# A graph-attention and top-2 expert kernel: the first expert tiles come from the fullest expert, and are loaded before the last rows are scattered

**Trace summary.** One profiled execution on the slowest core, in us unless ns is written; L12 is line 12 of the kernel. 1 busy time (PEld: TensorE's weight loads), 2 busy tenths in 40 slices (PEclk: granted clock), 3 DMA queues, 4 the chain that ended last, 5 costly groups with the idle time before them and its releaser, 6 DMA issues.

```text
span 865.6 us, 23790 instructions
## 1 busy us (share of the span) xinstructions
PE 682.9 (79%) x6837; PEld 567.6 (66%) x6838; DVE 671.9 (78%) x2419; ACT 553.0 (64%) x1043; POOL 548.6 (63%) x552
## 2 busy tenths in 40 slices
PE   6888888888877885682999999999999999981000
PEld 4666666666565664311889999999999999981000
DVE  5799999999999999590778777777777777771990
ACT  3797777887888885240777777777777777760000
POOL 1016777777777777773477777777777777775000
PEclk9999999999999996555999999999999999995555
DMA  6744111111111111123444444444444444432999
GB/s 198 206 136 126 50 55 54 55 54 52 53 55 55 54 52 54 54 88 72 68 95 97 96 97 98 99 92 98 98 96 97 94 96 98 96 80 71 422 404 281
DMA packets 172247, 92.97 MB, mean 107 GB/s; under 512 B 121208, under 2 KB 160781, under 8 KB 170144
## 3 DMA queue, kind: packets, MB, share of 16 engines
q1 hardware_dynamic: 138656, 49.81, 23.7%
q0 software_dynamic: 16896, 34.12, 12.6%
q10 hardware_dynamic: 16640, 8.39, 3.2%
HBM read 30.74 MB, written 44.73 MB: 87 GB/s over the span
## 4 chain that ended last, share of the span: by engine, by line
issue 27%; POOL 24%; DVE 22%; ACT 11%; PE 6%; DMA 5%; POOLq 1%; SPq 0%; ACTq 0%; DVEq 0%
POOL y_d L481 21%; POOL rows_d L471 3%; ACT arena L555 3%; ACT arena L544 3%; ACT arena L496 2%; DVE st L645 2%; DMA w2h<-y_d 2%; DVE row_out L776 1%; DVE st L836 1%; DVE mv L652 1%; DVE x L947 1%; DVE x L949 1%; ACT arena L563 1%; DVE nmx L820 1%; DMA w2l<-y_d 1%
## 5 line engine op out<-in xcount | busy, mean ns | idle before, releaser
L481 POOL DMA_INDIRECT y_d<-w_stage,y_idx x272 | 290.1, 1067 | 105.5 <-issue 105.2
L471 POOL DMA_INDIRECT rows_d<-row_out,idx x256 | 252.5, 987 | 99.8 <-issue 78.8
L581 ACT ACTIVATE arena<-ps 128x1024 f32<-128x1024 f32 x136 | 138.9, 1021 | 104.6 <-PE ps L1102 103.3
L1115 PE MATMUL ps<-w2h,arena 128*128 x2176 | 197.7, 220 | 3.0 <-DVE arena L921 3.0
L1115 PE MATMUL ps<-w2l,arena 128*128 x1088 | 192.3, 220 | 0.0
L1115 PEld LDWEIGHTS ps<-w2h,arena 128*128 128x128 f16 x2176 | 165.4, 98 | 10.6 <-issue 3.4
L921 DVE TENSOR_TENSOR arena<-arena 128x1024 f16<-128x1024 f32 x136 | 161.1, 1223 | 13.0 <-ACT arena L585 13.0
L1100 PE MATMUL ps<-w_stage,w1h 128*128 128x256 f16 x544 | 149.1, 274 | 22.3 <-DMA w_stage<-rows_d 20.6
L1101 PE MATMUL ps<-w_stage,w1h 128*128 128x256 f16 x544 | 149.0, 274 | 0.0
L1102 PE MATMUL ps<-w_stage,w1l 128*128 128x256 f16 x544 | 149.0, 274 | 0.0
L585 ACT CAST arena<-arena 128x1024 f16<-128x1024 f32 x136 | 142.2, 1045 | 8.0
(11 more groups left out here) (174 smaller groups left out, 1213.2 us busy)
## 6 DMA issues: line engine op xcount, KB each, us to landing
x<-in_x_dram SPq DMA_DIRECT2D x16, 512.0 KB, 3.8
out_dram<-x ACTq DMA_DIRECT2D x16, 512.0 KB, 6.2
y_d<-w_stage,y_idx POOLq DMA_INDIRECT x272
w_stage<-in_L_ffn_W_dram SPq DMA_DIRECT2D x16, 256.0 KB, 5.8
rows_d<-row_out,idx POOLq DMA_INDIRECT x256, 2.3
w1h<-y_d SPq DMA_DIRECT2D x4, 1024.0 KB, 7.5
w1l<-y_d SPq DMA_DIRECT2D x4, 1024.0 KB, 7.6
w2h<-y_d SPq DMA_DIRECT2D x4, 1024.0 KB, 8.1
```

What stands on the lines that cost most here:

```text
L471: pool.indirect_dma_start(rows_d[:, :], bass.IndirectOffsetOnAxis(ap=idx[:, kg, n:n + 1], axis=0), row_out[:, kg, n % GB, :], None).then_i ...
L481: pool.indirect_dma_start(y_d[:, :], bass.IndirectOffsetOnAxis(ap=y_idx[:, k, c:c + 1], axis=0), yw[:, k % YB, c, :], None, bounds_check=P ...
L581: act.activation(hid(q)[:, v, :], ps_up[:, v, :], ACT.Gelu, scale=1.0 / WS).then_inc(s_gelu, 1)
L1115: last = pe.matmul(ps_y(q)[:, n, :], part(q)[:, c, n * 128:(n + 1) * 128], w[:, v], start=c == 0 and m == 0, stop=c == HC - 1 and m == 2)
```

**Timings so far.**

| | before |
|---|---|
| median of 3 runs | 866.7 us (863.55 to 867.63) |
| profiled execution | 867.35 us, span 865.6 us |
| PE, DVE, ACT, POOL busy | 79%, 78%, 64%, 63% |
| L471 scatters of rows, 256 | 252.5 us busy, mean 987 ns |
| L481 scatters of results, 272 | 290.1 us busy, mean 1067 ns |

**Reference program.**

```python
x = x + gnn(layernorm(x), adj, W, a)        # softmax over masked neighbours, then elu
# mixture, on N = 128*128 = 16384 tokens
probs = softmax(xt @ Wr + br)
top_p, top_idx = top_k(probs, 2)
weights = top_p / top_p.sum(-1, keepdims=True)
xn = (xt - mu) * rsqrt(var + 1e-5)
xe = xn * ln_g[e] + ln_b[e]
h = gelu(xe @ W1[e] + b1[e])                # 128 -> 512
y = h @ W2[e] + b2[e]                       # 512 -> 128
x = x + sum over the two chosen experts of weights * y
```

**Modification.** The table turns the order of tiles: the first eight half tiles are taken from the start of the expert with the most rows, the others follow in the old order. SyncE loads tiles 0 to 3 as soon as the table is there, the first four low halves are done (`s_w_lo` 4, which frees the staging buffers under `rT`) and all scatters but those of the last four groups have landed. The pads and the waits for them and for all scatters come after these loads. TensorE issues the count matmul after the first fold, not the second; two matmuls without use (`keep_clock`, 128x512 bf16) stand ahead of each fold, and twelve after the table. TensorE still waits for all sixteen low halves before its first tile.

```diff
@@ sync
             sp.wait_ge(s_tab, 1)
+            rows_h = rows_d.bitcast(F16)
+            row_regs = [sp.alloc_register(f"sp_row{n}") for n in range(4)]
+            def load_rows(t, k):
...
+            assert RB * TP <= PAIRS // E - 4 * GB * N
+            for q in range(4):
+                sp.wait_ge(s_scat[q], 128 * (NG // 4 - 1))
+            sp.wait_ge(s_w_lo, 4)
+            for k in range(RB):
+                load_rows(k, k)
             no_pair = pad[:, :].rearrange("p (c r) -> p c r", c=1).to_broadcast([128, TH // 128, ROW])
             for e in range(E):
...
             sp.wait_ge(s_pads, 16 * (E + 1))
             for q in range(4):
                 sp.wait_ge(s_scat[q], 128 * (NG // 4))
-            sp.wait_ge(s_w_lo, 2 * E)
...
-            for k in range(RB):
-                load_rows(k, k)
@@ vector
-            c = Chain(dve, s_tab_chain, 0, 33)
+            c = Chain(dve, s_tab_chain, 0, 43)
             c(dve.tensor_copy(seen_b[:, :], seen[:, :]))
+            c(dve.tensor_scalar(first_no[:, :], tile_no[:, :], float(2 * RB), None, ALU.is_lt))
             dve.wait_ge(s_cnt_ps, 1)
...
+            c(dve.tensor_copy(cnt[:, :], ps[:, 7, 0:E]))
+            c(dve.tensor_reduce(most[:, :], cnt[:, :], AXX, ALU.max))
+            c(dve.tensor_scalar(cnt[:, :], cnt[:, :], most[:, 0:1], None, ALU.is_equal))
...
+            c(dve.tensor_tensor(cnt[:, :], cnt[:, :], t0[:, 0:E], ALU.mult))
+            c(dve.tensor_reduce(turn[:, :], cnt[:, :], AXX, ALU.max))
+            c(dve.tensor_scalar(turn[:, :], turn[:, :], float(2 * RB), None, ALU.add))
+            c(dve.tensor_scalar(past[:, :], tile_no[:, :], turn[:, 0:1], -float(2 * RB), ALU.is_lt, ALU.mult))
+            c(dve.scalar_tensor_tensor(turned[:, :], first_no[:, :], turn[:, 0:1], past[:, :], ALU.mult, ALU.add))
+            c(dve.tensor_tensor(turned[:, :], turned[:, :], tile_no[:, :], ALU.add))
...
-            c(dve.tensor_scalar(rf[:, :], tile_no[:, :], float(TH), None, ALU.mult))
+            c(dve.tensor_scalar(rf[:, :], turned[:, :], float(TH), None, ALU.mult))
             for e in range(1, E):
-                c(dve.tensor_scalar(past[:, :], tile_no[:, :], t0[:, e:e + 1], None, ALU.is_ge))
+                c(dve.tensor_scalar(past[:, :], turned[:, :], t0[:, e:e + 1], None, ALU.is_ge))
@@ tensor
+            def keep_clock(scrap, n):
+                for _ in range(n):
+                    pe.matmul(scrap.rearrange("p (b d) -> p b d", b=GB), ident_b[:, :],
+                              mask_b[:, :].unsqueeze(1).to_broadcast([128, GB, 128]), start=True, stop=True)
             def fold_weights(e):
...
+                keep_clock(ps_w(e), 2)
                 pe.matmul(ps_w(e), w_fold[:, e, :], w_stage[:, 2 * e, :], start=True, stop=False)
...
                 if isinstance(s, int) and s == NG + 2:
                     fold_weights(0)
-                    fold_weights(1)
...
             pe.matmul(ps[:, 7, 0:E], ones_b[:, :], seen_b[:, :], start=True, stop=True).then_inc(s_cnt_ps, 1)
-            for e in range(2, E):
+            for e in range(1, E):
                 fold_weights(e)
             pe.wait_ge(s_tab, 1)
+            keep_clock(ps[:, 7, :], 12)
             pe.wait_ge(s_w_lo, 2 * E)
```

More of the change, by code:

```diff
@@ L152, in program @@
         t0 = sb("t0", [128, E + 1])
+        cnt = sb("cnt", [128, E])
+        most = sb("most", [128, 1])
+        turn = sb("turn", [128, 1])
+        turned = sb("turned", [128, TABW])
+        first_no = sb("first_no", [128, TABW])
         jump = sb("jump", [128, E])
@@ L397, in load_rows @@
                         .then_inc(s_rT[k], 16)
+            assert RB * TP <= PAIRS // E - 4 * GB * N
+            for q in range(4):
+                sp.wait_ge(s_scat[q], 128 * (NG // 4 - 1))
+            sp.wait_ge(s_w_lo, 4)
             for k in range(RB):
                 load_rows(k, k)
+            no_pair = pad[:, :].rearrange("p (c r) -> p c r", c=1).to_broadcast([128, TH // 128, ROW])
+            for e in range(E):
+                n_e = sp.value_load(tabs[0:1, 2 * TABW + e:2 * TABW + e + 1], min_val=0, max_val=B * N)
+                sp.dma_start(rows_d[bass.ds(n_e + e * CAP, TH), :].rearrange("(c p) r -> p c r", p=128),
+                             no_pair).then_inc(s_pads, 16)
+            sp.dma_start(rows_d[E * CAP:E * CAP + TH, :].rearrange("(c p) r -> p c r", p=128),
+                         no_pair).then_inc(s_pads, 16)
+            sp.wait_ge(s_pads, 16 * (E + 1))
+            for q in range(4):
+                sp.wait_ge(s_scat[q], 128 * (NG // 4))
             def reload_rows(i, k):
@@ L971, in fold_weights @@
                 pe.matmul(ps_w(e), b1_sel[:, e, :], b1_l[:, :], start=False, stop=True).then_inc(s_w_fold_ps, 1)
[L973 to L976, removed]
             def transposes(dst, src, q):
```

**Outcome.** Faster: a run takes 1.1% less time than it did.

The changed kernel takes 856.25 us (median of 4 runs, 854.3 to 856.88) against 866.24 us for the kernel before on the same chip: ratio 0.9885, 95% interval 0.9855 to 0.9914. The forecast was 854.5 us with a range of 849.5 to 860. The profiled execution took 856.88 us, with a span of 854.9 us against 865.6.

A forecast was written before the change was run, and what follows sets the result against it. It took the wait for scatters and tile 0's load, then a full PE, as bounds. An earlier start (9 to 16 us), tile 0's clock (1 to 2 more) and a stall (some 5 back) gave about 12: 854.5 us, range 849.5 to 860.

The forecast's parts named there:

- What bound the start: Before the expert tiles: without the wait for scatters and load, folding of weights on VectorE binds; PE starts near 391 us.
- longer table chain: Folding of weights on VectorE: about ten more steps in the table's chain cost some 2.4 us.
- earlier count matmul: Folding of weights: the count matmul, one fold earlier, gives about 2 us back.
- new wait: At tile 4: pads behind the first loads make it ready near 418 us, so PE stalls some 5 us.
- the shift of 12 us: Expert stage as a whole: it moves forward by about 12 us in either clock case.
- tile 0 at full clock: PE's first expert tile: it runs at full clock, which gains 1 to 2 us more.
- the head start reaches the end: Expert stage, PE busy 59.06 of 60 us: whatever it starts earlier, it ends earlier.
- strongest way to no gain: Pads and transposes delay tile 4, or GpSimd doesn't take up the head start: about 866 us; chance of slower 0.02.

**Why the prediction was right.**

The kernel became 1.15% faster, from 866.24 to 856.25 us, and the main cause is the earlier load of the first four expert tiles. With the loads put back behind the pads and all scatters, and everything else of the change kept, the kernel took 866.82 us beside 866.8 for the kernel before. Below, a tile's weighting is VectorE's last step on it, and shows when the tile is done.

- **What bound the start.** The prediction said that PE's 20.24 us of idle ahead of the expert stage were a wait for the last scatters, their landing and then the load, and that without it VectorE's low halves would set the start, near 391 us. PE started at 390.13 us, released by the last low half, with seven scatters still to start on GpSimd beside the new loads. The longer table chain cost 1.49 us (13.52 against 12.03 us from the counts to the first low half), and the earlier count matmul gave 2.68, so the low halves ended 1.2 us earlier. The prediction had put the longer chain at 2.4.
- **What came back as a new wait.** The prediction said that the pads, now behind the loads, would make tile 4 ready near 418 us and stall PE by some 5. PE got tile 4 at 417.51, after 4.71 us of idle. Three runs show the cause. With the nine pads ahead of the first loads the start was at 396.89, there was no stall, and the time 856.74 us. With four pads in SyncE's free time, five between later loads, and tile 4 loaded without waiting for any of them, the wait was 0.71 us and the time 851.48. With one pad behind each of the loads of tiles 4 to 12, waited for before the next, the wait at tile 4 was 0.99 us, but these tiles were weighted 5.65 to 8.95 us apart, where 5.4 is usual: 861.43. That 418 was so close is in part luck. The nine pads were put at 10.7 us of SyncE's queue, scaled up from five that took 5.94, and took 9.95 in the kernel before and 9.5 here; their landing was put at about 1 us and took 2.56. The two errors nearly cancel.
- **What was mis-sized: the shift of 12 us.** PE's start on tile 4 moved by 11.52 us, as forecast, but its weighting by only 9.39. The missing 2.1 us lie in the tile itself. The stall of 4.71 us let the granted clock fall to 1.2 GHz, and the 24 matmuls of tile 4's first product took 0.42 us each with overlap, 5.1 us in all, where they take 2.6 at 2.4 GHz. That is 2.5 us; from its start on PE to its weighting tile 4 took 2.8 us longer than in the run with the pads in two lots, where it kept the full clock, and the kernel before had a delay of 0.7 of its own in this tile. The prediction had counted the stall and not what PE runs at after it. About 1.3 us came back, mostly since the kernel before had small delays at tiles 4 to 6 which the changed one has not; the sum was 10.7 in the profiled span and 10.0 in the medians.
- **What failed: tile 0 at full clock, worth 1 to 2 us.** The added matmuls did bring the folds to full clock in this trace (two large matmuls in 1.02 us, against 2.08), but the twelve after the table ended at 385.1, PE then had nothing to do for 5 us, and all 24 matmuls of tile 0's first product ran at half clock, 0.42 us each; in the kernel before it had been the first 16. So the first weighting moved by 16.04 us where the start had moved by 16.54: 0.5 us lost, not 1 to 2 won. Without any of the added matmuls the kernel took 852.98 us (ratio to before 0.9834, interval 0.9813 to 0.9856, against 0.9855 to 0.9914 for the changed kernel, measured on another occasion), so they earn nothing while tile 4 waits for the pads. Whether they cost something is less sure: the intervals just meet, and the trace shows a lead of 1.9 us at tile 4, 1.2 of it from when the clock came back within this tile. With 34 in place of 12, tile 0's first product ran at full clock and the time was 856.92 us, no gain. What they do where tile 4 does not stall is not shown.
- **That the head start reaches the end.** The prediction's strongest way to no gain was that GpSimd, whose scatters pace the stage closely, would not take it up. It did: the weightings are 5.4 us apart in both kernels, the last is 10.73 us earlier, and GpSimd's last scatter of results starts 10.75 earlier. Of a larger head start a part was lost: with the pads in two lots tile 4 was weighted 8.0 us earlier than in the changed kernel and the last tile 5.74, after a wait of 3.17 us for a scatter of results.

The Trainium skill, page "TensorE: Matmul & The Clock Gate", section "What's actually happening", says that the throttled state is the default and that activity releases it. The traces agree as to the two levels: 24 matmuls at 0.42 us right after waits of 4.71 to 4.99 us, 0.27 us each in the busy stage. They do not agree that activity is enough: in the kernel before PE was busy for all of the 23 us from 363 to 386, with folds, and the granted clock was 0.50 throughout. Here the measurement decides. Its section "HAM oscillation — how this bites in real kernels" says that a wait for a DMA can throttle the engine again so that the next work starts cold; tile 4 shows just that, at a price of 2.5 us in its first product.

**What to carry to other kernels.**

When a load is moved ahead of other work on the same queue, write down what moves behind it and who waits for that: here nine small pads, 9.5 us of SyncE's time and a landing of 2.56, gave back more than a third of the 16 us won. Placing four of them where the queue is idle and the others between later loads, and loading tile 4 ahead of any wait for them, brought 4.8 us more. Price a DMA that is waited for by issue and landing, not by issue alone; one pad per round with its wait cost 1.8 to 2.3 us behind its issue. And count for a stall of PE the work at half speed after it: here 4.7 us of stall and 2.5 more. Filler matmuls that end early are lost, as here 5 us ahead of tile 0; and when they did reach up to the real work, PE only waited for ScalarE and the next load instead.

**What the runs showed of the hardware.**

- The same two filler matmuls ahead of each fold raised the clock in one execution (0.98 granted from 365 to 375 us, folds 1.93 us apart) and not in another of nearly the same program (PE busy for all of the 33 us from 361 to 394, granted clock 0.50, folds 3.63 us apart). The program of PE ahead of and in the folds is the same in both.
- Tile 0's first product began at full clock where PE had been idle for 0.59 or 0.78 us ahead of it, and at half clock after 3.38 to 20.24 us. So slower folds could give a faster tile 0: in the run with the pads in two lots the clock fell while PE waited 3.37 us ahead of the last fold, this fold and the twelve filler matmuls then ran at half clock until 388.3, and tile 0 followed 0.78 us later at full clock. In the changed kernel the same work ran at full clock, ended at 385.1, and tile 0 ran at half.
- After an idle time the clock came back 3.2 us into the tile in the kernel without filler matmuls (at tile 0 after 3.38 us of idle, at tile 4 3.3 us in after 4.99), and about 3.3 us in also in the kernel before (after 20.24 us of idle) and with the loads put back and the filler kept (after 9.46). In the changed kernel it came only after the 5.1 us of tile 0's first product, and 5.7 us into tile 4.
- GpSimd's scatters of rows kept their pace (0.96 us each and 0.30 between) while SyncE loaded and transposed four tiles beside them; a load of four tiles took SyncE's queue 16.0 us beside them and 15.6 us without.
